# GpSimd multiplies the state by C in one scan unit of eight, in a 16-batch decoder layer

## The edit

Where v % 8 == 4 (64 units of 512), VectorE's scan writes its result to the SBUF tile `hc` instead of back to PSUM, first waiting for the TensorE sum that last read this tile. The multiplication by C is taken from VectorE's list and done by GpSimd, in place in `hc`; GpSimd has it in its list behind the u of unit v+3. TensorE's sum of the unit waits for GpSimd; ScalarE's exp of unit v+2 waits for the scan alone.

```diff
+TURN, SHARED = 8, 4
+def by_pool(v):
+    return v % TURN == SHARED
...
                     if at(b, UNITS, k // 2 - 2) > 0:
-                        act.wait_ge(s["hc"], at(b, UNITS, k // 2 - 2))
+                        act.wait_ge(*state_read(b, k // 2 - 2))
...
                 ah = flat(ah_ps[v % 2][:])
-                nc.vector.tensor_tensor_scan(ah, ah, flat(u[:, v % DEEP]), 0.0, ALU.mult, ALU.add).then_inc(s["scan"], 1)
+                to = ah
+                if by_pool(v):
+                    if at(b, UNITS, same_buffer(v)) > 0:
+                        dve.wait_ge(s["nsum"], at(b, UNITS, same_buffer(v)))
+                    to = flat(hc[:, v % DEEP])
+                nc.vector.tensor_tensor_scan(to, ah, flat(u[:, v % DEEP]), 0.0, ALU.mult, ALU.add).then_inc(s["scan"], 1)
...
-                        if k % 2:
+                        if k % 2 == 0:
+                            scan_unit(i, k // 2)
+                        elif not by_pool(k // 2):
                             times_c(i, k // 2)
-                        else:
-                            scan_unit(i, k // 2)
...
+            def times_c(b, v):
+                pool.wait_ge(s["scan"], at(b, UNITS, v))
+                tt(hc[:, v % DEEP], hc[:, v % DEEP], bcs[b % 2][:, v % M4, 1:2].to_broadcast([P, G, L]), ALU.mult, s["hc_pool"])
...
                     if 0 <= i < B and k % 2 == 0:
                         times_b(i, k // 2)
+                        if k // 2 >= DEEP and by_pool(k // 2 - DEEP):
+                            times_c(i, k // 2 - DEEP)
...
-                        pe.wait_ge(s["hc"], at(i, UNITS, v))
+                        pe.wait_ge(*times_c_done(i, v))
```

More of the change, by code:

```diff
@@ L92, with times_c_count @@
 PIECES, END = plan()
+TURN, SHARED = 8, 4
+def by_pool(v):
+    return v % TURN == SHARED
+def times_c_count(b, v):
+    done = [w for w in range(v + 1) if by_pool(w) == by_pool(v)]
+    return b * sum(by_pool(w) == by_pool(v) for w in range(UNITS)) + len(done)
 def batch_at(i, k, tau):
@@ L280, in build @@
                  "in_read silu_x sk_read silu_g d1_read bc_read far delta delta_out dx dx_out delta_in dx_in "
-                 "a u scan hc nsum skip_zero skip_id skip_ready yg r bc_stored x1 x2 x3 stored "
+                 "a u scan hc hc_pool nsum skip_zero skip_id skip_ready yg r bc_stored x1 x2 x3 stored "
                  "converted ffn_stored ring_used v_in pp base bent e2b e1b e1 e2 bb aa ev n2 n1 m1 den lnd rec dr newton "
@@ L294, in build, with state_read, times_c_done @@
         block = ctx.enter_context(nc.Block())
+        def state_read(b, v):
+            return (s["scan"], at(b, UNITS, v)) if by_pool(v % UNITS) else times_c_done(b, v)
+        def times_c_done(b, v):
+            b, v = b + v // UNITS, v % UNITS
+            return s["hc_pool" if by_pool(v) else "hc"], times_c_count(b, v)
         def bank_of(name, idx, b):
@@ L387, in load_bc @@
                     sp.wait_ge(s["u"], at(b - 2, UNITS, UNITS - 1))
-                    sp.wait_ge(s["hc"], at(b - 2, UNITS, UNITS - 1))
+                    for shared in (False, True):
+                        sp.wait_ge(*times_c_done(b - 2, max(v for v in range(UNITS) if by_pool(v) == shared)))
                 for t in range(T):
```

## The program it belongs to

```python
def step(h, inp):
    d_l, b_l, c_l, x_l = inp
    h = jnp.exp(d_l[:, :, None] * A) * h + (d_l * x_l)[:, :, None] * b_l[:, None, :]
    y_l = jnp.einsum('ben,bn->be', h, c_l)
    return (h, y_l)
...
y = ys.transpose(1, 0, 2) + x * W_D
y = y * jax.nn.silu(skip)
return resid + y @ out_w.T
```

## Where the time went without the edit

| | before |
|---|---|
| median of 3 runs | 2636.3 us (2634.98 to 2641.34) |
| the profiled execution's own time | 2634.49 us |
| its span in the profile | 2632.7 us |
| TensorE busy (matmul) | 2441.3 us, 93% |
| VectorE busy | 2344.6 us, 89% |
| GpSimd busy | 1850.8 us, 70% |
| ScalarE busy | 1796.2 us, 68% |

### Profiler output for the unedited kernel

How to read it: one execution, slowest core, us unless ns; L and a number is a source line. 1 busy time by engine, 2 the same in 40 slices (tenths; PEclk the granted TensorE clock), 3 DMA queues, 4 the chain that set the end, 5 groups by cost and what they waited for, 6 DMA issues and landing times. The chain is left out here.

```text
span 2632.7 us, 38490 instructions
## 1 busy us (share of the span) xinstructions
PE 2441.3 (93%) x13312; PEld 1796.6 (68%) x13312; DVE 2344.6 (89%) x1876; ACT 1796.2 (68%) x3817; POOL 1850.8 (70%) x939
## 2 busy tenths in 40 slices
PE   5658579999999999999999999999999999988888
PEld 4435347777777777777777777777777777756777
DVE  0689999999999999999999999999999999999431
ACT  3666677778776867777786877777686877756231
POOL 3677788786877778786877878687777878666110
PEclk9878789999999999999999999999999999989999
DMA  3768565757666585756657575756658575645333
GB/s 116 215 182 247 162 204 168 215 180 203 190 189 211 159 246 168 219 179 196 203 171 228 160 230 172 211 184 198 196 178 238 171 214 172 198 143 156 108 111 102
DMA packets 252978, 486.47 MB, mean 185 GB/s; under 512 B 30448, under 2 KB 162288, under 8 KB 248688
## 3 DMA queue, kind: packets, MB, share of 16 engines
q1 hardware_dynamic: 252784, 484.02, 61.6%
HBM read 432.78 MB, written 51.12 MB: 184 GB/s over the span
## 5 line engine op out<-in xcount | busy, mean ns | idle before, releaser
L918 POOL TENSOR_TENSOR u<-dx,bcs 128x1024 f32<-128x1024 f32 x512 | 1251.4, 2458 | 146.0 <-DVE ah_ps L710 142.8
L710 DVE TENSOR_TENSOR_SCAN ah_ps<-ah_ps,u 128x1024 f32<-128x1024 f32 x512 | 1171.4, 2288 | 66.9 <-ACT ah_ps L479 54.3
L479 ACT ACTIVATE ah_ps<-delta,neg_a 128x256 f32<-128x256 f32 x2048 | 863.6, 470 | 466.4 <-DVE hc L701 454.4
L1013 PE MATMUL job_ps<-xs,ring 128*128 128x256 f32 x2816 | 661.6, 386 | 2.5 <-DVE xs L701 2.5
L701 DVE TENSOR_TENSOR hc<-ah_ps,bcs 128x1024 f32<-128x1024 f32 x512 | 621.6, 1214 | 7.4
L1013 PEld LDWEIGHTS job_ps<-xs,ring 128*128 128x128 f32 x2816 | 523.8, 190 | 134.0 <-issue 65.5
L1013 PE MATMUL job_ps<-rn,ring 128*128 128x256 f32 x2048 | 500.1, 394 | 13.4 <-issue 7.0
L1013 PEld LDWEIGHTS job_ps<-rn,ring 128*128 128x128 f32 x2048 | 388.8, 195 | 120.2 <-issue 62.6
L1113 PE MATMUL y_ps<-hc,pick 128*32 128x256 f32 x4096 | 346.4, 405 | 97.9 <-DVE hc L701 97.9
L1013 PE MATMUL job_ps<-h_sb,ring 128*128 128x256 f32 x1408 | 327.4, 384 | 1.0 <-DVE h_sb L704 1.0
L918 POOL TENSOR_TENSOR xc<-xc,taps 128x512 f32<-128x512 f32 x192 | 245.2, 1277 | 89.3 <-ACT xc L547 79.2
(11 more groups left out here) (91 smaller groups left out, 2291.8 us busy)
## 6 DMA issues: line engine op xcount, KB each, us to landing
ring<-ffn_d SPq DMA_DIRECT2D x224, 512.0 KB, 4.4
ring<-in_blocks SPq DMA_DIRECT2D x208, 512.0 KB, 5.5
dx<-dx_d SPq DMA_DIRECT2D x512, 128.0 KB, 3.8
delta<-delta_d SPq DMA_DIRECT2D x512, 127.5 KB, 4.0
bcs<-bc_d SPq DMA_DIRECT2D x64, 256.0 KB, 7.7
delta_d<-e_sb SPq DMA_DIRECT2D x16, 1024.0 KB, 6.5
dx_d<-v_sb SPq DMA_DIRECT2D x64, 256.0 KB, 3.7
ring<-ffn_d SPq DMA_DIRECT2D x32, 384.0 KB, 6.8
```

What stands on the lines that cost most here:

```text
L479: ins = nc.scalar.activation(ah_ps[k // 2 % 2][:, g], delta[:, e % 2, g], ACT.Exp, scale=neg_a[:, G * e + g, m:m + 1])
L710: nc.vector.tensor_tensor_scan(ah, ah, flat(u[:, v % DEEP]), 0.0, ALU.mult, ALU.add).then_inc(s["scan"], 1)
L918: nc.gpsimd.tensor_tensor(out_, a, b_, op).then_inc(s_out, 1)
L1013: return nc.tensor.matmul(to, lhs, rhs, start=(k == 0), stop=(k == n - 1))
```

## On the chip

The edit cost 1.8% of the run time.

The changed kernel takes 2683.96 us (2680.06 to 2688.28, 4 runs) against 2636.16 us before: a ratio of 1.0181, 95% interval [1.0168, 1.0193], so 48 us slower. The profiled execution took 2688.28 us, its span is 2686.5 us.

A forecast was written before the change was run, and what follows sets the result against it. It took TensorE to set the pace from 400 to 2300 us and VectorE to be the limit only at the two ends. Sum: 2636 - 10 + 18 = 2644 us, with a range of 2620 to 2672 us.

The forecast's parts named there:

- TensorE has nothing to gain in the full rows, and doesn't get a stop back: From 400 to 2300 us: TensorE busy 718.5 of 720 us, so time freed on VectorE buys nothing; stops stay lost.
- Four multiplications saved in each of the two rows at the ends, 10 us off: First and last batch rows, VectorE the limit: each shared unit saves one 1.21 us multiplication, about 10 us off.
- At unit 12 GpSimd's product is late and TensorE stands for 1.1 us: Unit 12: product ends at 1324.9, sum due 1323.9; 1.1 to 1.2 us in about 15 rows, about 18 us.
- At units 4, 20 and 28 VectorE's lead holds: At these shared units VectorE's lead was expected to cover the later product, about 4.7 us behind the scan with GpSimd free.

## Review

### Why the prediction missed the size

It said 2644 us in a range of 2620 to 2672, with slower as the likeliest side; the kernel takes 2684. The side and the first mechanism were right, the sum was 40 us short. (A unit is one of the 32 parts of a row's scan, u is the dx*B that GpSimd makes for it, and the product is the state times C, which TensorE then sums.)

**TensorE has nothing to gain in the full rows, and doesn't get a stop back.** Right for the first half: it was busy for 718.5 of 720 us before and for 700.7 after, and the twelve full rows of the batch became 3.9 us longer each, 47 us of the 48. A stop isn't simply added, though: it hid another wait behind it, as told below.

**Four multiplications saved in each of the two rows at the ends, 10 us off.** Half right. The first row became 5.4 us shorter (133.3 to 127.9), the last one 3.7 us longer (140.2 to 143.9). There VectorE's own operations took 3 us longer, and it stood for 4 us until TensorE's results came, where it had hardly waited before.

**At unit 12 GpSimd's product is late and TensorE stands for 1.1 us.** Right in mechanism, small in size: it stood for 1.54 us in each full row. The time of the product was right, 8.6 us behind the scan (8.63 measured). The time at which TensorE wants it was not: the prediction put the sums of units 11 and 12 evenly, 4.66 us apart, at 1323.9 us, and the trace of before has the sum of unit 12 here, 7.08 us behind the scan:

```profile
1323.42 0.64 PE L1113 MATMUL y_ps<-hc,pick 128*32 128x256 f32 x8
```

The 18 us of this term came out (1.54 us in twelve full rows are 18.5) because 1.1 to 1.2 us had been taken for 15 rows: two errors that cancel.

**At units 4, 20 and 28 VectorE's lead holds.** This is the step that failed first, and it had no working behind it. At unit 28 the lead held (ready 4.8 us behind the scan, wanted at 6.0), at unit 4 it was just too short (5.2 against 5.1, 0.13 us of idle time), and at unit 20 it was too short by 1 us: wanted at 9.6, ready at 10.6, 0.85 us of idle time per row, 10 us in all. GpSimd's list has a multiplication ahead there that waits 3.4 us for VectorE. That VectorE's freed 1.2 us don't bring it as much further ahead is likely, since its state scans wait longer for ScalarE's exp (69.8 us in the full stretch, 39.8 before); no run shows this alone.

**What the prediction left out: what the added operation does to the operations beside it.** This is the second step that failed, a cost put at nothing. It priced VectorE's relief at 1.21 us for each multiplication, which makes 78 us over all 64, and took every other duration as it was. VectorE's busy time fell by 5 us. Its scans and multiplications with two SBUF inputs took about 70 us longer on balance, since GpSimd's operations on SBUF now fell together with them: a scan of 0.67 us (`pp_den`, a running maximum) took 2.73 once in each full row, a scan of `bb_dr` (a running sum) 3.1 instead of 1.2. Both were on the way to TensorE. The trace of before has such a case, VectorE's normalisation of `xs` beside a u of GpSimd, where the same operation takes 1.2 us with GpSimd idle:

```profile
1331.57 3.01 DVE L701 TENSOR_TENSOR xs<-xs,rstd_var 128x1024 f32<-128x1024 f32 x1
```

**The main cause** is the moment at which GpSimd's added product, and the u that it displaces, run; the amount of work is not. With the same 64 products on GpSimd and only the order of its list changed, and one wait added to it, the kernel took 2628.8 us, below the 2637.2 of the kernel before. The moment acts in three ways, which were taken away one on top of the other:

- The product comes too late for TensorE's sum at units 12 and 20. Placed ahead of the u of the unit three later instead of behind it, with the same work, the kernel took 2664.8 us: 19 us back. With TensorE not waiting for the product at all (it sums another tile) it took 2666.0. With only these two units shared it took 2679.1 us, 41 of the 48 us lost; with only units 4 and 28 shared 2645.2 us.
- The product of unit 12 pushes a u of GpSimd into VectorE's scan of `pp_den`. VectorE's multiplication by C behind that scan comes 2 us later, ScalarE's exp waits for it, and the silu of `xc` stands behind in ScalarE's list. So TensorE waited 1.4 us per row at the product that reads `xc`, once the first wait no longer hid this one. With the u of unit 18 moved out of the way as well: 2643.8 us, 21 us back.
- At unit 28 the product, or with the product first the u beside it, meets VectorE's scan of `bb_dr`. VectorE frees a result bank late, and TensorE stands for 1.3 us in each row of the changed kernel. With GpSimd held back until that scan is over: 2628.8 us, 15 us back.

The three sum to 55 us, more than the 48 lost; the kernel ends 8 us below the one before, timed beside it (0.35%, interval 0.22 to 0.48%). The profiled executions have this at the ends, where VectorE is the limit, and not in the full rows: those took 1796.7 us against 1795.1, the first row 128.9 against 133.3, rows 2 and 3 286.9 against 289.8. The first row is as short in the changed kernel (127.9), so its gain comes from the sharing and is near the 5 us that the prediction had for it. Whether the moved u and the added wait would by themselves help the kernel before was not run.

How much each of the three costs by itself in the changed kernel can't be read from this order of removal: the first two lie one behind the other, and the 29 us of visible waits at units 12 and 20 gave back only 18 to 19 us. For the slow scan of `bb_dr` there is a nearly clean run: with units 4 and 28 alone shared 7 us were lost, 10.8 us of waiting for the result bank against 5 us gained in the first row, and late products at those two units cost 2 to 3 us of it. For the slow `pp_den` scan without a late product there is only the 21 us that its removal gave. The slower `e_num` multiplication (15 of its 20 us are left in the fastest kernel) cost nothing that was seen.

### What to carry to other kernels

Before work is moved to an engine with a third of its time free, look at the time it takes to get to the operation at each place where it is put, not at its busy share: at units 12 and 20, behind a full stretch of its list, the result came 8.6 and 10.6 us behind the scan, elsewhere 5. Compare that with the time at which the consumer began before, read at that place and not taken from an even spacing. Where VectorE reads two SBUF tiles, ask which GpSimd operation will run at that moment after the move, both the added one and those that it pushes back. And when a wait is taken away and only part of it comes back (18 of 29 us here), look for the next engine's result due at the same time, not for an error in the count.

### What was not expected of the hardware

- A VectorE scan with both inputs in SBUF that begins 0.34 us after a GpSimd multiplication on SBUF took 3.12 us instead of 1.20: it was held up for 1.92 us, nearly all of the 2.03 us that GpSimd still had to go, and not slowed by a share.
- The order decides who pays. Where GpSimd's 512-element multiplication `e_n` began 0.15 us behind a VectorE scan with two SBUF inputs (`aa`, 1.21 us), the scan kept its time and GpSimd took 2.11 to 2.14 us; its other multiplications of this size (`v_sb`) take 1.27 us in the median.
- A scan of 1024 elements with its first input in PSUM took 2.26 to 2.30 us in every place, to PSUM or to SBUF, with and without a GpSimd operation beside it.
